# Shared expert's block moved into the group, routing one block earlier, weight turns of the first drain in two parts

**Profile.** The page is one execution under the profiler, slowest core; times in us unless marked ns, Lnnn a source line. Parts: engine busy times, 40 slices in busy tenths (PEclk is TensorE's granted clock), DMA queues, the critical chain, the costliest instruction groups (busy, mean ns, idle before and its releaser), DMA issues. The chain is left out here.

```text
span 1636.2 us, 47653 instructions
## 1 busy us (share of the span) xinstructions
PE 1487.8 (91%) x15296; PEld 1079.9 (66%) x15297; DVE 1204.2 (74%) x2929; ACT 886.0 (54%) x1911; POOL 750.4 (46%) x956
## 2 busy tenths in 40 slices
PE   2999999999999983799669999999969999999998
PEld 2788788878878863699647787787744444444443
DVE  5788888888888873574148888887857677776774
ACT  1676777676677652456336666665624433344333
POOL 4234433443443444122377777777514444344443
PEclk9999999999999997899879999999979999999999
DMA  8600000000000034466300000000000000000000
GB/s 213 186 15 13 17 15 13 14 18 13 13 18 14 13 92 129 146 189 193 113 24 23 26 22 22 26 22 22 14 2 1 7 6 0 6 6 6 6 0 14
DMA packets 83525, 69.36 MB, mean 42 GB/s; under 512 B 17122, under 2 KB 72786, under 8 KB 83346
## 3 DMA queue, kind: packets, MB, share of 16 engines
q1 hardware_dynamic: 65794, 36.54, 8.1%
q0 software_dynamic: 12416, 30.17, 5.9%
q10 hardware_dynamic: 5264, 2.01, 0.4%
HBM read 41.41 MB, written 27.26 MB: 42 GB/s over the span
## 5 line engine op out<-in xcount | busy, mean ns | idle before, releaser
L1862 POOL TENSOR_TENSOR d_h<-d_a,d_wb 128x512 f32<-128x512 f32 x128 | 163.8, 1280 | 265.4 <-DVE d_a L1723 118.9
L1682 ACT ACTIVATE d_th<-d_g_bank 128x512 f32<-128x512 f32 x136 | 81.2, 597 | 236.5 <-PE d_u_bank L1616 229.8
L1712 DVE SCALAR_TENSOR_TENSOR d_a<-d_th,d_g_bank 128x512 f32<-128x512 f32 x136 | 93.1, 685 | 106.3 <-ACT d_th L1682 103.1
L1472 POOL DMA_INDIRECT c_fetched<-expert_outputs,c_out_rows x128 | 137.5, 1074 | 42.1 <-issue 41.1
L468 POOL DMA_INDIRECT expert_tokens<-r_kept,r_rows x128 | 130.8, 1022 | 53.5 <-issue 45.3
L1615 PE MATMUL d_g_bank<-d_xT,wT 128*128 (+1 forms) x272 | 142.2, 605 | 13.9 <-DVE d_h L1723 10.2
L1616 PE MATMUL d_u_bank<-d_xT,wT 128*128 (+1 forms) x272 | 139.8, 596 | 0.0
L1635 PE MATMUL d_y_bank<-d_h,wT 128*128 128x512 f32 x272 | 139.2, 592 | 0.5 <-PEq L80 0.3
L862 POOL TENSOR_TENSOR a_tmp<-a_mv,eps 128x1 f32<-128x1 f32 x32 | 14.5, 454 | 248.0 <-DVE a_mv L839 242.9
L682 PE MATMUL a_ring<-b_values,a_kvT 128*128 128x512 f32 x256 | 127.4, 607 | 0.9 <-PEq L68 0.6
L710 PE MATMUL a_ring<-a_kvT,b_values 128*128 128x256 f32 x512 | 117.9, 384 | 2.0 <-ACTq L68 1.0
(11 more groups left out here) (256 smaller groups left out, 3774.1 us busy)
## 6 DMA issues: line engine op xcount, KB each, us to landing
b_rows<-expert_tokens SPq DMA_DIRECT2D x192, 64.0 KB, 1.9
expert_outputs<-b_y POOLq DMA_DIRECT2D x48, 256.0 KB, 2.9
b_values<-in_L_ffn_values_dram SPq DMA_DIRECT2D x8, 512.0 KB, 6.4
ctx_sb<-in_ctx_dram SPq DMA_DIRECT2D x4, 512.0 KB, 7.9
x_sb<-in_x_dram SPq DMA_DIRECT2D x4, 512.0 KB, 7.7
expert_tokens<-r_kept,r_rows POOLq DMA_INDIRECT x128
c_fetched<-expert_outputs,c_out_rows POOLq DMA_INDIRECT x128, 2.6
out_dram<-x_sb SPq DMA_DIRECT2D x8, 256.0 KB, 2.3
```

What stands on the lines that cost most here:

```text
L1472: pool.indirect_dma_start(fetched[:, j, :], None, g["ys"], bass.IndirectOffsetOnAxis(rows_u[:, j:j + 1], 0), bounds_check=SLOTS0 * P - 1). ...
L1682: ins = act.activation(th[:, b % 2, :], banks["g"][:, b % 2, :], ACT.Tanh, scale=0.5)
L1712: return dve.scalar_tensor_tensor(a[:, b % 2, :], th[:, b % 2, :], 1.0, banks["g"][:, b % 2, :], ALU.add, ALU.mult)
L1862: ins = pool.tensor_tensor(h[:, b % 3, :], a[:, b % 2, :], wb[:, b % 2, :], ALU.mult)
```

**Starting point.**

| what | before |
|---|---|
| median of 3 runs | 1638.3 us (1638.12 to 1640.7) |
| profiled execution | 1637.84 us, span 1636.2 us |
| TensorE busy | 1487.8 us (91%) |
| VectorE busy | 1204.2 us (74%) |
| ScalarE busy | 886.0 us (54%) |
| GpSimd busy | 750.4 us (46%) |
| mean granted TensorE clock | 0.971 |
| last stage | from about 1225 us to the end |
| first stage's drain | from about 620 to 660 us |

**Computes.**

```python
x = x + tanh(g_xattn[0]) * L0_xattn(ctx, norm(x), ...)   # 16 heads
x = x + tanh(g_ffn[0])   * L0_ffn(norm(x), ...)          # 64 experts, top 4
x = x + tanh(g_xattn[1]) * L1_xattn(norm(x), ctx, ...)   # 16 heads
x = x + tanh(g_ffn[1])   * L1_ffn(norm(x), ...)          # 32 experts + shared

def _L0_ffn_ref(x, expert_sel, keys, values):
    sel = sigmoid(xf @ expert_sel.T)
    sel_val, sel_idx = top_k(sel, 4)
    ...

def _L1_ffn_ref(x, gate_w, gate_bias, expert_gate, expert_up, expert_down, shared_gate, ...):
    topk_idx, topk_w = _gate(x, gate_w, gate_bias)   # 2 of 4 groups, then 8 of 32
    g = einsum('th,eih->eti', x, expert_gate)
    u = einsum('th,eih->eti', x, expert_up)
    outs = einsum('eti,ehi->eth', silu(g) * u, expert_down)
    final = (gathered(outs, topk_idx) * topk_w).sum(1)
    return final + mlp(x, shared_gate, shared_up, shared_down)
```

**Modification.** The shared expert's gate and up products get banks of their own (the ones that serve the router's transposes and the way back), and its tanh and products get tiles of their own; the block runs between blocks 9 and 10, its down product in block 12. A group ends with block 15. VectorE's routing of the next group runs in blocks 6 to 13 instead of 7 to 14. The experts' products `h` have four slots instead of three. In the first drain six of fourteen sets of weights are turned ahead of the last iteration; the other eight lie between that tile's logits and its rank on TensorE, and between its tanh and the copy of its kept rows on ScalarE; the sum for the output bias comes after the iteration.

```diff
+WEIGHTS_AHEAD = 6
     def on_scalar(self, act, it, part, ahead_of_kept=None):          # Route
         act.activation(self.th[:, :], self.bank[:, P:P + E0], ACT.Tanh, scale=0.5)...
+        if ahead_of_kept is not None:
+            ahead_of_kept()
         ...
         act.activation(self.kept[:, :], self.xf[:, :], ACT.Copy)...
...
                             route.on_tensor(pe, it - 2, ("v2", "y", "pt0").index(n))
+                            if n == "y" and isinstance(it, int) and it == TILES + 1:
+                                finish.on_tensor(pe, WEIGHTS_AHEAD, len(finish.sets))
+                        if not runs(n, it):
+                            PE.skip(pe, n, it)
+                            continue
                         if n in RING:
...
-                    pe.wait_ge(SC.sem, SC.at("y", TILES))
-                    finish.on_tensor(pe)
+                    finish.on_tensor(pe, 0, WEIGHTS_AHEAD)
                 over_tiles(nc.tensor, body, ahead_of_last=weights_ahead)
+                finish.bias_on_tensor(pe)
                 plan.on_tensor(pe)
...
-        th = m.sb("d_th", [P, 2, BANK])
-        a = m.sb("d_a", [P, 2, BANK])
+        th = m.sb("d_th", [P, 3, BANK])
+        a = m.sb("d_a", [P, 3, BANK])
-        h = m.sb("d_h", [P, 3, BANK])
+        h = m.sb("d_h", [P, 5, BANK])
...
-        PE = Steps(m.sem("d_pe"), blocks(lambda b: [f"gu{b}"] + ([f"wb{b}"] if b < SH else []) + [f"d{(b - 2) % NB}"]
-                                         + {3: ["back"], 5: ["x"], 6: ["logits"], 16: ["wt"]}.get(b, [])))
+        PE = Steps(m.sem("d_pe"), blocks(lambda b: [f"gu{b}", f"wb{b}", f"d{(b - 2) % SH}"]
+                                         + {3: ["back"], 5: ["x"], 6: ["logits"], 9: [f"gu{SH}"], 12: [f"d{SH}"],
+                                            15: ["wt"]}.get(b, [])))
...
-        ROUTE = {0: ["stats"], 1: ["go", "aggr"], 3: ["norm"], 4: ["y"], 7: ["sc", "choice"], 8: ["go_top", "top"],
-                 9: ["gs", "gt", "eq", "eqtri"], 10: ["beat", "rank", "gm", "masked"], 11: ["go_top8", "top8"],
-                 12: ["go_left", "left", "picked"], 13: ["w", "wsum", "wsum_eps", "wrec", "wts"],
-                 14: ["w1", "rest1", "w2", "rest2", "w3"]}
-        VE = Steps(m.sem("d_dve"), blocks(lambda b: [f"a{b}", f"b{b}"] + ROUTE.get(b, [])))
+        ROUTE = {0: ["stats"], 1: ["go", "aggr"], 3: ["norm"], 4: ["y"], 6: ["sc", "choice"], 7: ["go_top", "top"],
+                 8: ["gs", "gt", "eq", "eqtri"], 9: ["beat", "rank", "gm", "masked"],
+                 11: ["go_top8", "top8", "go_left", "left"], 12: ["picked", "w", "wsum", "wsum_eps", "wrec"],
+                 13: ["wts", "w1", "rest1", "w2", "rest2", "w3"]}
+        VE = Steps(m.sem("d_dve"), blocks(lambda b: [f"a{b}", f"b{b}"] + ROUTE.get(b, [])
+                                          + ([f"a{SH}", f"b{SH}"] if b == 10 else [])))
...
+        def gate_bank(b):
+            return banks["in"][:, :] if b == SH else banks["g"][:, b % 2, :]
+        def up_bank(b):
+            return banks["back"][:, :] if b == SH else banks["u"][:, b % 2, :]
+        def h_slot(b):
+            return h[:, 4, :] if b == SH else h[:, b % 4, :]
...
-                pe.wait_ge(VE.sem, VE.at(f"b{b - 2}", it) if b >= 2 else VE.at(f"b{SH - b}", it - 1))
+                if b == SH:
+                    pe.wait_ge(SC.sem, SC.at("logits", it))
+                    pe.wait_ge(VE.sem, VE.at("y", it))
+                else:
+                    pe.wait_ge(VE.sem, VE.at(f"b{b - 2}", it) if b >= 2 else VE.at(f"b{SH - 2 + b}", it - 1))
...
-                    if b < 2:
-                        pool.wait_ge(PE.sem, PE.at(f"d{NB - 2 + b}", it))
+                    if b < 4:
+                        pool.wait_ge(PE.sem, PE.at(f"d{SH - 4 + b}", it if b >= 2 else it - 1))
                     else:
-                        pool.wait_ge(PE.sem, PE.at(f"d{b - 3}", it) if b > 2 else PE.at(f"d{SH - 2}", it - 1))
+                        pool.wait_ge(PE.sem, PE.at(f"d{b - 4}", it))
```

More of the change, by code:

```diff
@@ L389, in on_tensor, with on_scalar @@
                       stop=True).then_inc(PE.sem, 1)
-    def on_scalar(self, act, it, part):
+    def on_scalar(self, act, it, part, ahead_of_kept=None):
         if part == 0:
@@ L727, in body @@
                             pe.wait_ge(SC.sem, SC.at(RING[i], it if i >= 0 else it - 1))
-                        if not runs(n, it):
-                            PE.skip(pe, n, it)
-                            continue
                         step = {"pv": pv, "pt": t_probs}[n[:2]] if n[0] == "p" else emit[n[0]]
@@ L743, in _, with rest_of_weights @@
             def _(act):
+                def rest_of_weights():
+                    finish.on_scalar(act, WEIGHTS_AHEAD, len(finish.sets))
                 def body(it):
@@ L746, in body @@
                         if n in ("v2", "k0") and routes(it - 2):
-                            route.on_scalar(act, it - 2, ("v2", "k0").index(n))
+                            last_one = isinstance(it, int) and it == TILES + 1
+                            route.on_scalar(act, it - 2, ("v2", "k0").index(n), rest_of_weights if last_one else None)
                         if not runs(n, it):
@@ L787, in body @@
                         ins.then_inc(SC.sem, 1)
-                over_tiles(nc.scalar, body, ahead_of_last=lambda: finish.on_scalar(act))
+                over_tiles(nc.scalar, body, ahead_of_last=lambda: finish.on_scalar(act, 0, WEIGHTS_AHEAD))
                 plan.tails(act, nc.scalar, mybir.EngineType.Activation, TAILS[0], TAILS[1], g["tails_act"])
@@ L905, in __init__, with on_tensor @@
         self.sets = [range(k, min(k + 4, BLOCKS)) for k in range(0, BLOCKS, 4)]
-    def on_tensor(self, pe):
+    def on_tensor(self, pe, first, end):
         g = self.g
-        pe.wait_ge(g["raw_in"], g["n_raw"])
-        for n, blocks in enumerate(self.sets):
+        if first == 0:
+            pe.wait_ge(g["raw_in"], g["n_raw"])
+        for n, blocks in list(enumerate(self.sets))[first:end]:
             if n >= 4:
@@ L916, in on_tensor, with bias_on_tensor @@
             last.then_inc(self.turned, 1)
+    def bias_on_tensor(self, pe):
+        g = self.g
         pe.wait_ge(g["weights1_in"], g["n_late"])
@@ L922, in on_tensor, with on_scalar @@
         last.then_inc(self.biased, 1)
-    def on_scalar(self, act):
+    def on_scalar(self, act, first, end):
         g = self.g
-        for n, blocks in enumerate(self.sets):
+        for n, blocks in list(enumerate(self.sets))[first:end]:
             act.wait_ge(self.turned, n + 1)
@@ L1575, in blocks @@
             names = []
-            for b in range(NB):
+            for b in range(SH):
                 names += at(b)
             return names
-        PE = Steps(m.sem("d_pe"), blocks(lambda b: [f"gu{b}"] + ([f"wb{b}"] if b < SH else []) + [f"d{(b - 2) % NB}"]
-                                         + {3: ["back"], 5: ["x"], 6: ["logits"], 16: ["wt"]}.get(b, [])))
-        SC = Steps(m.sem("d_act"), blocks(lambda b: [f"th{b}"] + ([f"wb{b}"] if b < SH else [])
-                                          + {1: ["ev"], 5: ["xin", "x"], 6: ["logits"], 16: ["wt"]}.get(b, [])))
@@ L1584, in __init__, with half @@
-        ROUTE = {0: ["stats"], 1: ["go", "aggr"], 3: ["norm"], 4: ["y"], 7: ["sc", "choice"], 8: ["go_top", "top"],
-                 9: ["gs", "gt", "eq", "eqtri"], 10: ["beat", "rank", "gm", "masked"], 11: ["go_top8", "top8"],
-                 12: ["go_left", "left", "picked"], 13: ["w", "wsum", "wsum_eps", "wrec", "wts"],
-                 14: ["w1", "rest1", "w2", "rest2", "w3"]}
-        VE = Steps(m.sem("d_dve"), blocks(lambda b: [f"a{b}", f"b{b}"] + ROUTE.get(b, [])))
+        def half(b):
+            return 2 if b == SH else b % 2
@@ new lines, in __init__ @@
+        PE = Steps(m.sem("d_pe"), blocks(lambda b: [f"gu{b}", f"wb{b}", f"d{(b - 2) % SH}"]
+                                         + {3: ["back"], 5: ["x"], 6: ["logits"], 9: [f"gu{SH}"], 12: [f"d{SH}"],
+                                            15: ["wt"]}.get(b, [])))
+        SC = Steps(m.sem("d_act"), blocks(lambda b: [f"th{b}", f"wb{b}"]
+                                          + {1: ["ev"], 5: ["xin", "x"], 6: ["logits"], 10: [f"th{SH}"],
+                                             15: ["wt"]}.get(b, [])))
@@ L1589, in __init__ @@
         PO = Steps(m.sem("d_pool"), ["c0", "c1", "c2", "r1", "r2"] + [f"c{b}" for b in range(3, SH)])
-        LATE = (f"d{NB - 2}", f"d{NB - 1}", "ev", "back", "y")
+        LATE = (f"d{SH - 2}", f"d{SH - 1}", "ev", "back", "y")
         EARLY = ["x", "xin", "logits", "wt", "r1", "r2"] + [n for b in ROUTE for n in ROUTE[b] if n != "y"]
@@ L1612, in gate_up @@
                     pe.wait_ge(SC.sem, SC.at("x", it - 1))
-                pe.wait_ge(VE.sem, VE.at(f"b{b - 2}", it) if b >= 2 else VE.at(f"b{SH - b}", it - 1))
+                if b == SH:
[3 more added lines that the diff above has]
```

(47 more changed lines are left out.)

**Outcome.** Faster: a run takes 0.94% less time than it did.

| what | before | after |
|---|---|---|
| median | 1638.3 us (1638.12 to 1640.7) | 1623.45 us (1622.36 to 1624.73) |
| ratio after to before | | 0.9906 (95%: 0.9889 to 0.9923) |
| profiled execution, its span | 1637.84, 1636.2 us | 1622.74, 1621.1 us |
| from TensorE's first gate product of the last stage to the end of the span | 415.3 us | 404.1 us |
| time between two turns of that stage | 51.08 us | 49.35 us |

What follows compares the result with a forecast made beforehand. The prediction took TensorE to bound the last stage, waiting only at the turn within a group. From 1638.3 us it took 10.2 (turns), added 1.1 (end) and took 4.5 (drain): 1624.7, predicted as 1625 us, range 1621 to 1632.

Steps and rivals of the forecast that it cites:

- TensorE's wait at the turn: Last stage, between groups: the next group's first gate matmul waits for the shared block's product; all 10.2 us over seven turns go.
- The end: Very end of the last stage: the last down product now waits for a GpSimd product of 1.26 us; about 1.1 us back.
- a lag of at most 1.6 us: Last stage: VectorE takes the shared block's two steps in block 10, with routing spread; lag no more than before.
- The drain: First drain: with six of fourteen weight sets ahead, the last tile's router starts earlier; counts come about 4.5 us earlier.
- the eight later sets: First drain: the other eight weight sets, about 0.53 us each on ScalarE, run beside VectorE's choice.
- The way to slower: Blocks 10 to 14: VectorE lags, gate matmuls stall 32 us over eight groups, about 1657 us; slower by over 0.2%: 0.04.

**Why the prediction was right, and where it was off.**

The kernel took 1623.45 us where 1625 (1621 to 1632) was predicted, 14.85 us less against 13.6 in the sum.

- **Main cause: TensorE's wait at the turn.** The prediction said that TensorE bounds the last stage and loses its time only where the next group's first gate product waits for the shared expert's product. With the last stage's part of the change alone the kernel took 1626.72 us, 11.1 us less than the kernel before, which took 1637.8 beside it; the whole change gave 14.85 (from 1638.3). The seven waits are gone from the trace. The runs do not separate the block's place from its own banks and the fourth slot for the experts' products, which came with it.
- **Its size was too small.** The prediction took off the 10.2 us that the trace lists as waits: 1.52 us in each of six turns and 1.14 in the first. From the weight transposes to the up product, over the stop, TensorE took some 1.7 us less in each of the six and 1.36 in the first, 11.7 in all. So a stop cost 0.2 us more than its listed wait. The list counts from the modelled end of the last matmul; in the stream after, the gate product starts 0.22 us behind the start of the four short transposes, which themselves last 0.39, and this overlap is lost at a stop. A run with two stops a group agrees: with the routing moved up and the shared block left last, the list had 1.39 and 0.29 us a turn, and the turns were 2.17 us longer than the 49.35 after the change, 0.49 more than listed. The Trainium skill's page "TensorE: Matmul & The Clock Gate" (Part 2, Step-by-step: what each phase is for) says that a matmul's drain overlaps the next one's fill in a stream and not in isolation; these rows agree.
- **The end.** Predicted was 1.1 us given back, as the last down product now hangs on GpSimd's product. The last group's output came 46.44 us after the one before it instead of 45.57, so 0.9 us; TensorE waits 0.99 us there.
- **VectorE.** The prediction counted a lag of at most 1.6 us in the new order and no stalls. In one group the longest was 1.34 us: block 14's first step starts at 1414.06 where its tanh (1412.01 plus 0.60) and the usual 0.11 us allow 1412.72. No gate product inside a group waits for VectorE. What it did not say is that the earlier routing is a condition of the gain. With the shared block inside and the routing left late the kernel took 1639.43 us, 5.6 us more than with the faster drain alone: TensorE waited 10.0 us in all for the routing weights it transposes at the turn, and the turns were 51.52 us apart in the median. With the routing moved up and the shared block left last it took 1639.18 us. Either half alone made the last stage slower.
- **The drain.** Predicted was 4.5 us. The drain's part alone took 1633.82 us, 4.0 us less (the interval of its ratio gives 2.0 to 5.2). From tile 30's tanh to the counts the two traces before and after show 4.4 us less, but single traces scatter: from tile 30's first score to the counts three traces of the old drain show 19.6, 18.9 and 17.7 us, three of the new one 15.1, 14.6 and 14.5, in the mean 4.0 less. The trace on which the prediction rests was the slowest of the old ones: TensorE's granted clock was 0.50 (1.2 GHz) from 623 to 625 us there, and the 55 weight transposes took 7.77 us, against 6.13 in the trace where it stayed at 1.00. One step was too kind: the eight later sets do not quite hide behind VectorE's choice. TensorE is at them until 632.76 and starts the rank at 633.23, where the choice had ended at 632.24: 1.0 us between them (0.47 of it idle), where before it was 0.06.
- **The sum.** With 11.7 off at the turns, 4.0 off in the drain and 0.9 back at the end it is 14.8 us, as measured. That the forecast came so near owes something to luck: 1.5 us too little at the turns and 0.5 too much in the drain cancel in part.
- **The way to slower** was stalls of the gate products around blocks 10 to 14. They did not come. In one group after, the shared block puts 1.71 us of TensorE's work between the gate products of blocks 9 and 10 (4.51 us apart instead of 2.80), and VectorE's two more steps take 1.46 us (1402.02 to 1403.48); that this is why is likely and was not tested by itself.

**What to carry to other kernels.**

The shorter block cost this kernel 1.73 us a turn at the end of a pipelined group, where the next group waited on its buffers. Such a block can go inside, on buffers of its own; then look at what the bounding engine does at the turn next, since the wait moves to the next late input (here the routing weights). Price such a stop by the distance between turns, not by the listed wait (1.73 us against 1.52). Before a term is taken from a single trace of a short stretch, look at its granted clock there, and at other traces of the same code. Work that nobody needs yet can stand in a latency chain's gaps, but it delays what lies behind it in the same engine's program (1.0 us at the rank here).

**What the runs showed of the hardware.**

A short VectorE operation with two inputs in SBUF that starts just behind a GpSimd product can last until that product has ended. After the change the sum of scores and bias started 0.10 us behind GpSimd's product and took 1.32 us:

```profile
1388.54 1.27 POOL L1898 TENSOR_TENSOR d_h<-d_a,d_wb 128x512 f32<-128x512 f32 x1 [1.96 <-ACT d_th_l L1731]
1388.64 1.32 DVE L1802 TENSOR_TENSOR d_choice<-d_scores,gate_bias 128x128 f32<-128x128 f32 x1
```

Before the change the same sum started just ahead of GpSimd's product and took 0.29 us:

```profile
1401.22 0.29 DVE L1766 TENSOR_TENSOR d_choice<-d_scores,gate_bias 128x128 f32<-128x128 f32 x1
1401.28 1.35 POOL L1862 TENSOR_TENSOR d_h<-d_a,d_wb 128x512 f32<-128x512 f32 x1 [2.43 <-DVE d_scores L1758]
```

The Trainium skill's page "SBUF — State Buffer" (Who interferes with whom) says that a VectorE operation with two inputs in SBUF contends with a GpSimd operation that reads SBUF, and that the order of issue decides which of the two blocks; these rows agree. Moving routing pieces thus changes their price: the seven sums of the last stage took 3.1 us before and 8.2 after. Other pieces became shorter or longer, and VectorE's busy time went from 1204.2 to 1209.7 us for the same number of instructions. TensorE shows no wait for it inside a group.
